# Mask addition on VectorE, maximum subtraction on GpSimd, later lags and a new order in the slots

## The chip, the cores and the metric

The program runs on one core of one Trainium2 chip. The metric is the device time of one execution in microseconds. The kernel before took 1651.64 us (median of three runs, 1651.06 to 1654.09).

## The reference

The input x is (8, 256, 128): eight batches of 256 tokens. It is layer-normalised to xn. One branch is a gated linear recurrence over time. The other, which takes nearly all the time, is six transformer layers over xn:

```python
for i in range(DEPTH):                       # 6
    x = attn_layer(shift_tokens(x), Wqkv[i], q_scale[i], k_scale[i], Wo[i]) + x
    x = ffn_layer(shift_tokens(x), ln_g[i], ln_b[i], W1[i], b1[i], W2[i], b2[i]) + x
# attn_layer: 16 heads of 64; q and k are l2-normalised, scaled and rotated (with xpos scale);
# local_attention, windows of 32 queries, each sees its own and the previous window (64 keys):
sim = jnp.einsum('bhwie,bhwje->bhwij', bq, bk2) * QK_SCALE
sim = jnp.where(mask, -jnp.finfo(sim.dtype).max, sim)   # i<j, i>j+32, or no window before
attn = jax.nn.softmax(sim, -1)
out = jnp.einsum('bhwij,bhwje->bhwie', attn, bv2)
# ffn_layer: layer norm, W1 to 2 x 341, a * gelu(gate), W2
```

The output is x + s * silu(g), with s the recurrence's result and g that of the layers.

## The kernel before

**Steps and slots.** A step is one batch in one layer; there are 48, and each has eight slots. A slot starts one unit (one of q or k, 128 tokens, 512 columns) of the current step; every other part of the work follows with a fixed lag in slots. The constants `L_...` are the lags of attention (lines 44 to 46), `F_...` those of the output projection and the feed-forward part (lines 48 and 49), and `TX` (line 50) is the slot in which the next step's input is transposed. `unit`, `quad` and `batch` (lines 70 to 90) say what is due in slot v: with lag L, a quad is due in slots with v - L even, a batch where v - L is a multiple of 8. So a lag of 31 is slot 7 of a later step and 34 is slot 2. Each engine runs its own queue in the order in which its `step` function writes it, slot after slot; semaphores tie the engines together. Nothing is reordered at run time: what stands behind a waiting instruction on its engine waits too.

**A unit's way.** TensorE projects x, split into a high and a low part, in three passes (`project`, lines 499 to 504) into one PSUM bank, `QK_ps` (QKb in the profile). ScalarE squares it (line 712). VectorE multiplies it by two rotary tables into a buffer `t12` (line 882) and TensorE may only then write the bank again (`wait(pe, t12_done, g)`, line 516). GpSimd adds the two products (line 1052, "addition"). VectorE sums the squares (line 891) and finds 1/sqrt with a chain of eight small operations (lines 926 to 939, "Newton"), twice a step. GpSimd scales by it (line 1027, "scale"), TensorE transposes (line 544), and ScalarE copies to QT or KT (line 721). V goes through the same kind of projection into the second half of the score banks (line 574), to `v_tok` (line 752), and by 30 DMAs a step, issued by SyncE, into the layout of P.V (line 425).

**A quad's way** (four head pairs' tiles, 128 x 512 values, every second slot). TensorE writes the mask into two banks, as a bf16 product of identity and mask (line 554), and adds 64 small score products (line 561). VectorE takes the maximum (line 910) and subtracts it (line 915) into E. ScalarE takes the exponential (line 727), VectorE the sum and its reciprocal (lines 900 and 904), GpSimd normalises (line 1034). TensorE transposes (line 582, into the first of the score banks), ScalarE copies (line 737), 64 products make P.V (line 636) and ScalarE copies them to OT (line 766).

**The rest of a batch.** Output projection in four pieces (line 531), residual sum (line 867), three DMAs that shift the tokens (lines 412 to 414), statistics (lines 945 and 949), layer norm on GpSimd (lines 1041 to 1047, four operations), transpose (line 610), scale and shift (line 759), W1 in three chunks (lines 662 and 663), gelu (line 772), product (line 957, "hidden"), W2 (line 601), residual sum (`finish`, line 965). ScalarE's gelu and exponential need different tables, so it loads a table twice a step.

**A new layer.** Every eighth step the weights change: SyncE loads six blocks, ScalarE rounds them (`round_weights`) and GpSimd subtracts to get the low part (`split_weights`, line 1009). VectorE rebuilds the rotary tables (line 854).

**The end.** After the last step y, which was saved to DRAM, is loaded back and transposed, silu is taken (line 779), and VectorE does a product and a sum for each of eight batches (lines 975 and 977), each followed by its store.

Of the kernel before, what the change touches and what calls it, by code (L numbers as in the profile page):

```python
# [9 lines left out]
BF16 = mybir.dt.bfloat16  # L10
# [5 lines left out]
P = 128  # L16
# [24 lines left out]
Y_BACK = STEPS * SLOTS + 19  # L41
# [127 lines left out]
def gated_mix_kernel(nc, x, rec_w, rec_b, wqkv, wo, w1, w2, params, qk_scales, consts, y_spill, out):  # L169
    with ExitStack() as ctx:  # L170
# [9 lines left out]
        ident_bf = sb("ident_bf", [P, P], BF16)  # L180
        mask_bf = sb("mask_bf", [P, 4 * KEYS], BF16)
# [50 lines left out]
        y_back = V[:, 1, 0:4, :].rearrange("p a b -> p (a b)").rearrange("p (b n) -> p b n", b=B)  # L232
# [43 lines left out]
        zeroed = sem("zeroed")  # L276
        s_ready, max_done, sub_done, exp_done = sem("s_ready"), sem("max_done"), sem("sub_done"), sem("exp_done")
# [62 lines left out]
        def _(sp):  # L340
# [57 lines left out]
            def step(s, par, b_):  # L398
                for v in range(SLOTS):
                    if LEAD <= s < LEAD + (DEPTH - 1) * B:  # L400
                        load_layer(s, v, b_)
                    if s * SLOTS + v == Y_SLOT:
# [28 lines left out]
            sp.wait_ge(y_saved, 16)  # L431
            sp.wait_ge(o_ready, QUADS)
            sp.dma_start(y_back, y_spill).then_inc(in_y, 16)
            sp.dma_start(x_tok, x.rearrange("b (t p) d -> p (b t) d", p=P)).then_inc(in_x2, 16)
# [8 lines left out]
        def _(pe):  # L443
# [53 lines left out]
            pe.wait_ge(set_dve, 4)  # L497
# [8 lines left out]
            def step(s, par, b_):  # L506
                for v in range(SLOTS):
                    g = s * SLOTS + v
                    if live(g, UNITS):
# [9 lines left out]
                    for k in range(QPS):  # L519
                        f, pr = batch(s, par, v, F_WO + k)  # L520
                        if f is not None:
                            if k == 0:
                                if pr == 0:
                                    wait(pe, in_wo, (f // B + 1) * 16)
                                n = begun(s, v, F_W1)
                                wait(pe, hid_done, (n - 1) * NCH + 2)
                            wait(pe, o_evac, f * QPS + k + 1)
                            for h in (2 * k, 2 * k + 1):
                                for t in range(NT):

                                    mm = pe.matmul(BANK_WO[:, D * t:D * (t + 1)], OT[:, pr, h, P * t:P * (t + 1)],  # L531
                                                   wo_sb[:, h, :], start=(h == 0 and t == 0), stop=(h == HP - 1),
                                                   skip_group_check=True)
                            if k == QPS - 1:
                                mm.then_inc(wo_ready, 1)

                    recurrence(in_fill(s, v, 0))

                    u, vv, st, pr = unit(s, par, v, L_TR)
                    if live(u, UNITS):  # L540
                        wait(pe, qk_norm, u + 1)
                        wait(pe, tr_evac, u)
                        for i in range(4):
                            mm = pe.transpose(VT_ps[:, P * i:P * (i + 1)], t12[:, vv, P * i:P * (i + 1)], ident)  # L544
                        mm.then_inc(tr_ready, 1)

                    a, k, st, pr = quad(s, par, v, L_S)
                    if live(a, QUADS):
                        if k % 2 == 0:
                            wait(pe, tr_evac, st * SLOTS + 4 * (k // 2 + 1))  # L550
                        wait(pe, pt_evac, pt_units(s, v))
                        wait(pe, v_evac, v_units(s, v - 1, L_V))
                        for p in range(2):
                            pe.matmul(S2[:, p, 0:4 * KEYS], ident_bf[:, :], mask_bf[:, :], start=True, stop=False,  # L554
                                      skip_group_check=True)
                        for ct in range(4):
                            hp, tile = 2 * k + ct // 2, ct % 2
                            for w in range(WPT):
                                tok = P * tile + WIN * w
                                for p in range(2):  # L560
                                    mm = pe.matmul(S2[WIN * w:WIN * (w + 1), p, KEYS * ct:KEYS * (ct + 1)],  # L561
                                                   QT[64 * p:64 * (p + 1), 0, hp, tok:tok + WIN],
                                                   KT[64 * p:64 * (p + 1), pr, hp, tok:tok + KEYS],
                                                   start=False, stop=ct == 3, skip_group_check=True)
                        mm.then_inc(s_ready, 1)

                    u, vv, st, pr = unit(s, par, v, L_V)
                    if live(u, UNITS) and vv % 2 == 0:
                        c = vv // 2
                        if c % 2 == 0 and st % B == 0:  # L570
                            wait(pe, lo_done[4 + c // 2], st // B + 1)
                        wait(pe, v_evac, v_units(st, vv, 0) - 1)
                        wait(pe, sub_done, s_units(s, v))
                        project(V_ps, pr, c % 2, V_COLS[c // 2]).then_inc(v_ready, 1)

                    a, k, st, pr = quad(s, par, v, L_PT)
                    if live(a, QUADS):
                        wait(pe, p_norm, a + 1)
                        wait(pe, sub_done, upto(a + 2, QUADS))
                        wait(pe, pt_evac, a)  # L580
                        for ct in range(4):
                            mm = pe.transpose(PT_ps[:, P * ct:P * (ct + 1)], E[:, k, P * ct:P * (ct + 1)], ident)  # L582
                        mm.then_inc(pt_ready, 1)

                    if v == TX and live(s + 1, STEPS):

                        wait(pe, ff_final, s + 2 - B)
                        wait(pe, ff_final, begun(s, v, F_W2))
                        wait(pe, xn_done, begun(s, v, F_XT))
                        for t in range(NT):  # L590
                            mm = pe.transpose(BANK_TX[:, P * t:P * (t + 1)], xt[:, (s + 1) % B, t, :], ident)
                        mm.then_inc(tx_ready, 1)

                    f, pr = batch(s, par, v, F_W2)
                    if f is not None:
                        if f % B == 0:
                            wait(pe, in_w2, (f // B + 1) * 16)
                        wait(pe, hid_done, (f + 1) * NCH)
                        for t in range(NT):
# [527 lines left out]
```

## Time and profile before

| | us |
|---|---|
| median of three runs | 1651.64 |
| the profiled execution | 1658.21 |
| its span, first to last instruction | 1656.4 |
| TensorE busy | 1570.9 (95%) |
| VectorE busy | 1419.4 (86%) |
| GpSimd busy | 1233.0 (74%) |
| ScalarE busy | 1110.8 (67%) |

The granted TensorE clock is 0.988 on average and full in all slices of the steady part. A row of the order of time gives the start in microseconds, the duration, engine and line, operation, operands, count, and in brackets the idle time before it with what ended it. Ends of matmuls are modelled, so the distance between two starts says more than the duration. POOL is GpSimd, DVE VectorE, ACT ScalarE, PE TensorE.

### The profile page before, as it was taken

How to read it: one execution, taken by the hardware profiler on the slowest of the kernel's cores; microseconds unless marked ns; L12 is line 12 of the kernel's file. 1: busy time of each engine (PE TensorE's matmuls, PEld its weight loads, DVE VectorE, ACT ScalarE, POOL GpSimd, SP SyncE). 2: the span in 40 equal slices, each digit the busy share in tenths (PEclk: the TensorE clock that was granted, in tenths of full speed). 3: DMA queues.
4: the chain of work that ended last, by engine and by line, in shares of the span. 5: the costliest groups of instructions: out<-in, count | busy, mean ns of one | idle time of the engine just before them, and what ended most of it. 6: DMA issues, size and time to landing. Idle time of an engine off the chain costs nothing.

```text
span 1656.4 us, 75425 instructions
## 1 busy us (share of the span) xinstructions
PE 1570.9 (95%) x31996; PEld 1315.8 (79%) x31996; DVE 1419.4 (86%) x2757; ACT 1110.8 (67%) x1980; POOL 1233.0 (74%) x1200
## 2 busy tenths in 40 slices
PE   5889999999999999999999999999999999999996
PEld 3467888788888788888888888788888878888875
DVE  5788999899889888989988988989899988989952
ACT  4266767777767776777766767776677776676762
POOL 2478788877778877777887777788777888777841
PEclk9799999999999999999999999999999999999997
DMA  3132223333223323222333322333322333322322
GB/s 112 28 96 69 68 72 85 86 83 81 69 69 84 90 66 94 70 69 72 96 76 75 86 68 69 93 79 82 82 68 70 95 79 79 81 69 66 74 58 80
DMA packets 109743, 127.96 MB, mean 77 GB/s; under 512 B 52065, under 2 KB 55649, under 8 KB 109153
## 3 DMA queue, kind: packets, MB, share of 16 engines
q1 hardware_dynamic: 109408, 123.13, 29.5%
q8 instruction: 256, 4.19, 1.1%
q14 instruction: 79, 0.64, 0.1%
HBM read 20.27 MB, written 2.10 MB: 14 GB/s over the span
## 4 chain that ended last, share of the span: by engine, by line
PE 61%; DVE 12%; ACT 11%; issue 8%; POOL 6%; DMA 1%; SPq 1%; DVEq 0%; POOLq 0%
PE F L531 10%; PE O L636 9%; PE VTb L544 7%; PE S L561 6%; PE QKb L502 6%; PE F L601 4%; PE QKb L504 4%; PE QKb L503 4%; DVE t L882 3%; ACT L772 3%; PE S L582 3%; DVE mx L910 2%; ACT hid L772 2%; POOL t L1052 2%; PE S L554 2%
## 5 line engine op out<-in xcount | busy, mean ns | idle before, releaser
L1052 POOL TENSOR_TENSOR t<-t 128x512 f32<-128x512 f32 x384 | 492.6, 1283 | 187.1 <-DVE t L882 173.8
L882 DVE TENSOR_TENSOR t<-QKb,table 128x1024 f32<-128x1024 f32 x384 | 468.4, 1220 | 62.1 <-ACT sq L712 60.0
L1027 POOL TENSOR_TENSOR t<-t,rn 128x512 f32<-128x512 f32 x384 | 401.9, 1047 | 128.7 <-DVE rn L939 128.7
L712 ACT ACTIVATE sq<-QKb 128x512 f32<-128x512 f32 x384 | 231.4, 603 | 231.9 <-PE QKb L504 226.6
L636 PEld LDWEIGHTS O<-PT,V 64*64 64x64 f32 x12288 | 198.8, 135 | 57.8 <-issue 55.8
L636 PE MATMUL O<-PT,V 64*64 64x32 f32 x12288 | 218.7, 221 | 16.0 <-DVE rn L939 16.0
L891 DVE TENSOR_REDUCE ss<-sq 128x16 f32<-128x1024 f32 x192 | 232.0, 1208 | 0.0
L544 PE MATMUL VTb<-cst,t 128*128 128x128 f32 x1536 | 231.0, 273 | 0.2
L531 PEld LDWEIGHTS F<-wo_sb,OT 128*128 128x128 f32 x1536 | 202.1, 193 | 16.3
L1034 POOL TENSOR_TENSOR E<-E,rs 128x512 f32<-128x512 f32 x192 | 200.7, 1045 | 14.6 <-DVE rs L904 14.6
L544 PEld LDWEIGHTS VTb<-cst,t 128*128 128x128 f32 x1536 | 185.8, 141 | 31.3 <-POOL t L1027 3.0
L531 PE MATMUL F<-wo_sb,OT 128*128 128x128 f32 x1536 | 204.6, 277 | 0.0
L502 PE MATMUL QKb<-w_hi,x_hi 128*128 128x512 f32 x384 | 194.7, 507 | 10.0 <-DVE t L882 9.3
L561 PE MATMUL S<-KT,QT 64*32 64x64 f32 x12288 | 167.2, 224 | 6.1 <-issue 6.1
L561 PEld LDWEIGHTS S<-KT,QT 64*32 64x32 f32 x12288 | 135.0, 105 | 46.9 <-issue 46.8
L910 DVE TENSOR_REDUCE mx<-S 128x8 f32<-128x512 f32 x192 | 131.7, 686 | 38.9 <-PE S L561 37.0
L721 ACT COPY KT<-VTb 128x512 f32<-128x512 f32 x192 | 112.2, 585 | 72.1 <-PE VTb L544 72.1
L721 ACT COPY QT<-VTb 128x512 f32<-128x512 f32 x192 | 113.4, 591 | 67.9 <-PE VTb L544 67.9
L504 PE MATMUL QKb<-w_hi,x_lo 128*128 128x512 f32 x384 | 152.9, 398 | 0.0
L503 PE MATMUL QKb<-w_lo,x_hi 128*128 128x512 f32 x384 | 152.6, 397 | 0.0
L915 DVE TENSOR_TENSOR E<-S,mx 128x512 f32<-128x512 f32 x192 | 132.8, 692 | 6.6
L900 DVE TENSOR_REDUCE sm<-E 128x8 f32<-128x512 f32 x192 | 129.9, 676 | 5.6 <-ACT E L727 5.5
(152 smaller groups left out, 2775.9 us busy)
## 6 DMA issues: line engine op xcount, KB each, us to landing
V<-v_tok SPq DMA_DIRECT2D x1440, 64.0 KB, 2.0
w_raw<-in_wqkv SPq DMA_DIRECT2D x36, 256.0 KB, 3.3
wo_sb<-in_wo SPq DMA_DIRECT2D x6, 512.0 KB
xs<-xm SPq DMA_DIRECT2D x48, 64.0 KB
xs<-xm SPq DMA_DIRECT2D x48, 63.5 KB
w_sb<-in_w SPq DMA_DIRECT2D x6, 341.0 KB, 3.4
w_sb<-in_w SPq DMA_DIRECT2D x6, 192.0 KB, 3.4
y_spill<-OT SPq DMA_DIRECT2D x1, 1024.0 KB, 4.3
```

Source lines behind the costliest of these rows:

```text
L502: pe.matmul(out_, hi, w_hi[:, col:col + 512], start=True, stop=False)
L504: return pe.matmul(out_, lo, w_hi[:, col:col + 512], start=False, stop=True)
L531: mm = pe.matmul(BANK_WO[:, D * t:D * (t + 1)], OT[:, pr, h, P * t:P * (t + 1)], wo_sb[:, h, :], start=(h == 0 and t == 0), stop=(h == HP ...
L544: mm = pe.transpose(VT_ps[:, P * i:P * (i + 1)], t12[:, vv, P * i:P * (i + 1)], ident)
L561: mm = pe.matmul(S2[WIN * w:WIN * (w + 1), p, KEYS * ct:KEYS * (ct + 1)], QT[64 * p:64 * (p + 1), 0, hp, tok:tok + WIN], KT[64 * p:64 * (p ...
L636: mm = pe.matmul(O2[64 * c:64 * (c + 1), p, WIN * w:WIN * (w + 1)], V[64 * p:64 * (p + 1), pr, w, hp * DH:(hp + 1) * DH], PT[64 * p:64 * ( ...
L712: act.activation(sq[:, v % 4, :], QK_ps, ACT.Square).then_inc(sq_done, 1)
L721: act.copy(to[:, pr, 4 * half:4 * half + 4, at:at + P], VT_ps.rearrange("p (i q) -> p i q", i=4)).then_inc(tr_evac, 1)
L882: dve.tensor_tensor(t12[:, v:9 + v % 4:8 + v % 4 - v, :].rearrange("p c (h d) -> p c h d", h=8), QK_ps.rearrange("p (h d) -> p h d", h=8). ...
L891: dve.tensor_reduce(ss[:, vv // 4, 8 * (vv % 4):8 * (vv % 4) + 16], sq[:, vv % 4:vv % 4 + 2, :].rearrange("p a (h d) -> p (a h) d", h=8), ...
L1027: pool.tensor_tensor(w, w, rn[:, vv // 4, 8 * (vv % 4):8 * (vv % 4 + 1)].unsqueeze(2) .to_broadcast([P, 8, DH]), ALU.mult).then_inc(qk_nor ...
L1052: pool.tensor_tensor(w, w, t12[:, 8 + v % 4, :].rearrange("p (h c d) -> p h c d", h=8, c=2)[:, :, ::-1, :], ALU.add).then_inc(add_done, 1)
```

## The change

- The mask product and its bf16 operands are gone. The scores are written directly (`start=True`). VectorE adds the mask, an fp32 tile in SBUF, to the scores into E, and takes the maximum of E. GpSimd subtracts the maximum, one slot later (`L_SUB = 12`). V's projection and the transposes of P wait for the addition instead of the subtraction.
- Lags: exponential 12 to 13, normalisation 13 to 14, transpose of P 14 to 16, P.V 16 to 18, V 6 to 8, and the batch lags by one to four slots. `TX` goes from 4 to 7.
- The order inside a slot changes on every engine. TensorE: transposes of q and k first, then (slot 7) the transpose of the next input, the projection, the rest, scores last. VectorE: statistics, hidden chunks, residual sum and Newton ahead of the rotary product, then mask addition and maximum, exponential sum, square sum. ScalarE: exponential last. GpSimd: scale, normalisation, layer norm, subtraction, weight split, addition.
- The drain: y is loaded into `sq` and x into its tile while the last steps still run; silu and the two closing operations of the first six batches are done in slots 404 and 406 of the count, those of the last two at the end.
- The three passes of the projections stay.

```diff
-Y_BACK = STEPS * SLOTS + 19
+Y_LOAD, X_LOAD = STEPS * SLOTS + 4, STEPS * SLOTS + 8
+EARLY, GATED, MIXED = B - 2, STEPS * SLOTS + 20, STEPS * SLOTS + 22
+Y_BACK = STEPS * SLOTS + 21
-L_V = 6
-L_S, L_EXP, L_NORM, L_PT, L_PV = 11, 12, 13, 14, 16
-F_WO, F_MID, F_SH, F_ST, F_NM, F_XT, F_AFF = 21, 24, 24, 27, 28, 29, 29
-F_W1, F_GEL, F_HID, F_W2, F_END = 32, 32, 33, 35, 36
-TX = 4
+L_V = 8
+L_S, L_SUB, L_EXP, L_NORM, L_PT, L_PV = 11, 12, 13, 14, 16, 18
+F_WO, F_MID, F_SH, F_ST, F_NM, F_XT, F_AFF = 22, 26, 27, 31, 31, 32, 33
+F_W1, F_GEL, F_HID, F_W2, F_END = 34, 34, 35, 37, 38
+TX = 7
...
# TensorE, scores (last in the slot)
-                        for p in range(2):
-                            pe.matmul(S2[:, p, 0:4 * KEYS], ident_bf[:, :], mask_bf[:, :], start=True, stop=False,
-                                      skip_group_check=True)
...
-                                                   start=False, stop=ct == 3, skip_group_check=True)
+                                                   start=True, stop=True)
...
# VectorE, after the rotary product
+                        dve.tensor_tensor(Ek, Sv, cst[:, C_MASK:C_MASK + 4 * KEYS]
+                                          .rearrange("p (c k) -> p c k", k=KEYS).unsqueeze(1)
+                                          .to_broadcast([P, 2, 4, KEYS]), ALU.add).then_inc(mask_done, 1)
+                        wait(dve, mask_done, a + 1)
+                        wait(dve, sub_done, a - 3)
+                        dve.tensor_reduce(mx[:, k, :], E[:, k, :].rearrange("p (c k) -> p c k", k=KEYS), AX_X, ALU.max)\
+                           .then_inc(max_done, 1)
...
# GpSimd, after normalisation and layer norm, before weight split and addition
+                    a, k, st, pr = quad(s, par, v, L_SUB)
+                    if live(a, QUADS):
+                        wait(pool, max_done, a + 1)
+                        w = E[:, k, :].rearrange("p (c k) -> p c k", k=KEYS)
+                        pool.tensor_tensor(w, w, mx[:, k, :].unsqueeze(2).to_broadcast([P, 8, KEYS]),
+                                           ALU.subtract).then_inc(sub_done, 1)
...
# VectorE, the drain
+            def mix(batches):
+                dve.wait_ge(yT_ready, 1)
+                dve.wait_ge(in_x2, 16)
+                for b in batches:
+                    dve.wait_ge(g_done, b + 1)
...
+                    if s * SLOTS + v == MIXED:
+                        mix(range(EARLY))
...
+            mix(range(EARLY, B))
```

## Rows read from the trace of the kernel before

**Rows 1.** Windows: one step; stretch, its length, each engine's busy time, clock, DMA.

```profile
1013.27:1045.01 31.74, 31.40 (x665) 26.80 (x665) 28.51 (x56) 22.43 (x41) 24.68 (x25) 1.00 0.30 72
```

**Rows 2.** Order of time, TensorE, slots 3 and 4 of a step.

```profile
1012.10 0.38 PE L554 MATMUL S<-mask_bf,ident_bf 128*128 128x256 bf16 x2
1012.41 0.86 PE L561 MATMUL S<-KT,QT 64*32 64x64 f32 x64
1013.20 1.60 PE L601 MATMUL F<-w_sb,hid 128*128 128x128 f32 x12
...
1014.56 0.47 PE L502 MATMUL QKb<-w_hi,x_hi 128*128 128x512 f32 x1
...
1015.35 0.60 PE L544 MATMUL VTb<-cst,t 128*128 128x128 f32 x4
1015.70 0.48 PE L502 MATMUL S<-w_hi,x_hi 128*128 128x512 f32 x1
```

**Rows 3.** Order of time, TensorE, slot 0 to slot 1.

```profile
1000.87 0.60 PE L662 MATMUL F<-xc,w_sb 128*128 128x256 f32 x2
...
1002.69 1.14 PE L636 MATMUL O<-PT,V 64*64 64x32 f32 x64
1003.75 0.50 PE L502 MATMUL QKb<-w_hi,x_hi 128*128 128x512 f32 x1
```

**Rows 4.** Order of time, VectorE, slots 1 to 3.

```profile
1005.40 1.23 DVE L882 TENSOR_TENSOR t<-QKb,table 128x1024 f32<-128x1024 f32 x1 [1.05 <-ACT sq L712]
...
1007.86 0.18 DVE L926 TENSOR_SCALAR O<-ss 128x32 f32<-128x32 f32 x1
...
1009.57 1.22 DVE L882 TENSOR_TENSOR t<-QKb,table 128x1024 f32<-128x1024 f32 x1
1010.71 1.21 DVE L891 TENSOR_REDUCE ss<-sq 128x16 f32<-128x1024 f32 x1
1011.84 0.68 DVE L900 TENSOR_REDUCE sm<-E 128x8 f32<-128x512 f32 x1
1012.55 0.20 DVE L904 RECIPROCAL rs<-sm 128x8 f32<-128x8 f32 x1
...
1013.02 1.21 DVE L882 TENSOR_TENSOR t<-QKb,table 128x1024 f32<-128x1024 f32 x1
1014.15 0.68 DVE L910 TENSOR_REDUCE mx<-S 128x8 f32<-128x512 f32 x1
1014.86 0.69 DVE L915 TENSOR_TENSOR E<-S,mx 128x512 f32<-128x512 f32 x1
```

**Rows 5.** Waits: who waited, for whom, total us, times, longest.

```profile
PE O L636 <- DVE rn L939: 16.0, 47, 0.4
```

**Rows 6.** Groups, shapes apart: busy us, mean ns, idle before.

```profile
L554 PE MATMUL S<-mask_bf,ident_bf 128*128 128x256 bf16 x384 | 73.3, 273 | 2.3 <-ACT v_tok L752 2.2
...
L854 DVE TENSOR_TENSOR table<-cst,scales 128x256 f32<-128x256 f32 x12 | 13.7, 1179 | 0.0
```

**Rows 7.** Order of time, GpSimd, slots 4 to 6.

```profile
1016.55 0.20 POOL L1041 TENSOR_TENSOR rstd<-ln,eps 128x2 f32<-128x2 f32 x1
...
1019.19 1.28 POOL L1052 TENSOR_TENSOR t<-t 128x512 f32<-128x512 f32 x1
1020.43 1.05 POOL L1027 TENSOR_TENSOR t<-t,rn 128x512 f32<-128x512 f32 x1
1021.43 1.05 POOL L1034 TENSOR_TENSOR E<-E,rs 128x512 f32<-128x512 f32 x1
1022.44 1.27 POOL L1052 TENSOR_TENSOR t<-t 128x512 f32<-128x512 f32 x1
```

**Rows 8.** Order of time, ScalarE, slot 2.

```profile
1009.02 1.28 ACT L727 ACT_TABLE_LOAD   x1
1010.31 0.63 ACT L727 ACTIVATE E<-E 128x512 f32<-128x512 f32 x1
```

**Rows 9.** Order of time, VectorE, the last residual sum.

```profile
1647.39 0.42 DVE L965 TENSOR_TENSOR xt<-F,xm 128x256 f32<-128x256 f32 x1 [1.70 <-PE F L601]
```

More of the change, by code:

```diff
@@ L567, in step @@
+                    recurrence(in_fill(s, v, 0))
+                    f, pr = batch(s, par, v, F_HID)
+                    if f is not None:
+                        ff_w1(f, pr, [2])
                     u, vv, st, pr = unit(s, par, v, L_V)
@@ L572, in step @@
                         wait(pe, v_evac, v_units(st, vv, 0) - 1)
-                        wait(pe, sub_done, s_units(s, v))
+                        wait(pe, mask_done, s_units(s, v))
                         project(V_ps, pr, c % 2, V_COLS[c // 2]).then_inc(v_ready, 1)
[L576 to L599, printed above, removed]
-                            for r_ in range(NCH):
-                                mm = pe.matmul(BANK_W2[:, D * t:D * (t + 1)], hid[:, r_, P * t:P * (t + 1)], w2_sb[:, r_, :],
-                                               start=(r_ == 0), stop=(r_ == NCH - 1))
-                        mm.then_inc(w2_ready, 1)
                     f, pr = batch(s, par, v, F_XT)
@@ new lines, in step @@
+                    f, pr = batch(s, par, v, F_W2)
+                    if f is not None:
+                        if f % B == 0:
+                            wait(pe, in_w2, (f // B + 1) * 16)
+                        wait(pe, hid_done, (f + 1) * NCH)
+                        for t in range(NT):
+                            for r_ in range(NCH):
+                                mm = pe.matmul(BANK_W2[:, D * t:D * (t + 1)], hid[:, r_, P * t:P * (t + 1)], w2_sb[:, r_, :],
+                                               start=(r_ == 0), stop=(r_ == NCH - 1))
+                        mm.then_inc(w2_ready, 1)
@@ new lines, in step @@
+                    for k in range(QPS):
+                        f, pr = batch(s, par, v, F_WO + k)
+                        if f is not None:
+                            if k == 0:
+                                if pr == 0:
+                                    wait(pe, in_wo, (f // B + 1) * 16)
+                                n = begun(s, v, F_W1)
+                                wait(pe, hid_done, (n - 1) * NCH + 2)
+                            wait(pe, o_evac, f * QPS + k + 1)
+                            for h in (2 * k, 2 * k + 1):
+                                for t in range(NT):
+                                    mm = pe.matmul(BANK_WO[:, D * t:D * (t + 1)], OT[:, pr, h, P * t:P * (t + 1)],
+                                                   wo_sb[:, h, :], start=(h == 0 and t == 0), stop=(h == HP - 1),
+                                                   skip_group_check=True)
+                            if k == QPS - 1:
+                                mm.then_inc(wo_ready, 1)
@@ L868, in step @@
                                           ALU.add).then_inc(mid_done, 1)
-                    f, pr = batch(s, par, v, F_W2)
-                    if f is not None:
-                        hidden(f, pr, [2])
+                    if v == TX and live(s + 1, STEPS):
+                        stage_low(BANK_TX[:, 0:N], 1 - par, 2 * (s + 1))
                     f, pr = batch(s, par, v, F_HID)
```

288 lines of the change are left out of this document (140 added, 148 removed).

## The prediction

> **What bounds the kernel now.** I read the busy time of each engine in single steps first. In an undisturbed step of 31.74 us, TensorE is busy 31.40 us, VectorE 28.5, GpSimd 24.7 [rows 1]. So TensorE is the bound, VectorE is three microseconds behind and GpSimd seven. Then the order of time on each engine. The starts of TensorE's instructions follow each other without a hole: a Q/K projection takes 0.8 us from start to the next start, four transposes 0.35, two mask products 0.31, the 64 score products 0.79, the W2 group 1.36 [rows 2], W1's first two chunks 1.82, the 64 products of P.V 1.06 [rows 3]. VectorE also runs without a hole from slot 1 to slot 7: rotary product 1.13 to 1.14, square sum 1.13, maximum 0.71, exponential sum 0.71 [rows 4]. The table of waits has one wait of TensorE inside the steps worth naming: P.V on VectorE's Newton chain, 16.0 us in 47 waits [rows 5], which is 0.35 a step.
>
> Three engines are coupled in every slot. The Q/K projection has one PSUM bank. ScalarE squares it, then VectorE multiplies it by the tables, then TensorE may write it again. From the start of the projection (1003.75) to that of the rotary product (1005.40) go 1.65 us [rows 3, 4], and the product lasts 1.22, so no slot can be shorter than about 2.9 us.
>
> **The change, part by part.** (a) The mask product goes: four times 0.31 us a step [rows 2], 1.24 in all (the group of 384 is busy 73.3 us [rows 6], but the starts show the true price, some 60 us over 48 steps). A gap of about 0.1 before the scores, where the array changes shape, I take to stay: 0.4 back. (b) The Newton chain is ahead of its slot's work now, two slots before its reader, so the 0.35 wait goes. TensorE's own work becomes 31.74 - 1.24 + 0.4 - 0.35 = 30.55 us a step. Both ends: 30.15 without the gaps.
>
> (c) VectorE loses maximum and subtraction (0.71 and 0.6) and gets an addition and a maximum. The addition has the subtraction's shape and one PSUM input, so 0.69 and, with the maximum waiting on it, 0.71. The maximum is the exponential sum's shape on the same tile, 0.6 to 0.71. Net +0.0 to +0.1 an item, 29 us a step; the other end is (h).
>
> (d) GpSimd gets four subtractions of the shape of the normalisation, 1.00 us apart [rows 7]: 24.7 + 4.0 = 28.7 us a step. The nearest rows bound it: 0.69 if it ran as on VectorE [rows 4], 1.24 if it ran as its two-tensor addition [rows 7].
>
> The row says that GpSimd takes 1.05 for what VectorE does in 0.69, a ratio of 1.5 [rows 4, 7]. The Trainium skill (GPSIMD Engine Reference, 4.1 Engine selection) calls elementwise work with two inputs about 2 times slower there and advises against the move; by that ratio a subtraction would take 1.38 and two of them would make the chain below 0.7 longer a step. The row is milder than the rule.
>
> (e) No engine's sum is over 30.6, so sums alone promise 1.2 us a step. What decides is the order. Call K3 the start of the projection in slot 3 and add up along the new queues:
>
> K3 to the rotary product of slot 3: 1.65. To that of slot 4, VectorE does the product 1.13, mask addition 0.71, maximum 0.6, exponential sum 0.71, reciprocal 0.12: 3.27. But the sum waits for an exponential. In slot 3 ScalarE does square (ends K3 + 1.62), copy (2.1), gelu of the third chunk (0.47, to 2.57), table load 1.28 and exponential 0.63 [rows 8], so to K3 + 4.4, where VectorE would have asked at 1.65 + 2.44 = 4.1. So 3.6. In the kernel before, the load lay in slot 2, beside other work.
> To the product of slot 5: product 1.13, square sum 1.13, third hidden chunk 0.35 (reciprocal and chunk are 0.47 together), Newton 1.71, all in front of it now: 4.32 [rows 4].
> K3 to K6 is then 1.65 + 3.6 + 4.32 + 1.27 = 10.85, while TensorE's own work in these three slots is 2.75 (projection 0.8, W1's third chunk 0.8, scores with gap 0.85, transposes 0.35) + 3.5 + 3.4 = 9.7. So TensorE stands 1.1 us a step near slot 5: slots 4 and 5 are VectorE's heaviest pair and TensorE's lightest.
>
> (f) From the end of slot 5's product (1.22 after its start) GpSimd has no hole any more. Addition 1.24, scale 1.0, normalisation 1.0, subtraction 1.0, addition 1.24 (slot 6); scale 1.0, layer norm 2.64, addition 1.24 (slot 7: layer norm lands in the slot before an even one); scale, normalisation, subtraction, addition 4.24 (slot 0); scale 1.04 (slot 1). Sum 15.6 to 15.7 [rows 7]. This last scale is what the transposes of slot 2 need, and they are now **ahead** of that slot's projection in TensorE's queue, where before they came behind it: 0.4 more. So K2 of the next step is 1.22 + 15.7 + 0.4 = 17.3 after slot 5's product. TensorE alone would be there after 1.27 + (30.55 - 9.7 - 5.25) = 16.9.
> K2 to K3 is pure TensorE: projection 0.8, V projection 0.8, P.V with gap 1.15, transposes 0.4, W1 1.7, transposes 0.4: 5.25.
>
> (g) Sum of the ring: 1.65 + 3.6 + 4.32 + 17.3 + 5.25 = 32.1, and 32.2 with 0.05 us of semaphore latency at the GpSimd hand-overs. Against 31.74 it is **+0.45 a step**. Layer norm takes part from the fourth step on, so 44 steps: +20 us.
>
> (h) Does the mask addition suffer from GpSimd? VectorE's product of two SBUF tensors (the table, 128x256) took 1.18 us on average [rows 6], against 0.42 for the same width from PSUM [rows 9]. The Trainium skill (GPSIMD Engine Reference, 8. Key points) says that the two engines share their SBUF interfaces when VectorE has two SBUF inputs. The mask addition has one (scores are in PSUM), like the rotary product, whose 1.22 does not move. By that rule nothing is added; I take nothing, and +0.8 an addition as the other end.
>
> (i) At five layer changes GpSimd also splits six weight blocks, 1.24 each, and the table pair costs VectorE 2.4. Before, GpSimd had seven spare microseconds a step for it; now it has three, and two of the splits (slots 6 and 7) are in the chain of (f). The kernel before already pays some 3 us a change; I add 0.5 each, 2.5 us, with 0 and 7 each (all six exposed) as ends.
>
> (j) Drain. The last sum of the last batch starts at 1647.39 [rows 9], 9.0 us before the end. Six batches less behind it save about 4.5. But these six pairs of operations, 0.79 each, stand in front of the last batch's statistics in VectorE's queue, and the 16 transposes of y in front of W2 of the batch before: some 3 back. Two slots more of depth and no masks cancel. I take -2, ends -8 and +4. The loads of y and x issued earlier on SyncE pass between V moves and cost an issue each, nothing. Two copies at the start go: -0.5.
>
> **Sum.** 1656.4 + 20 + 2.5 - 2.5 = 1676.4 in terms of the profiled span; that execution took 1658.21, and the median of the runs is 1651.64. The difference of +20 goes to the median: **1672 us**.
>
> **The rivals.** *TensorE's order binds, the saving arrives* (the other side): if the waits at slots 3 to 5 and the transposes of slot 2 are met in time, the step is 30.55 and the time 1651.6 - 1.19 x 46 = 1597. For it: no engine's sum exceeds 30.6, and the softmax chain has two slots more from scores to P.V. Against it: the VectorE piece of 10.85 is made of measured distances. It decides from a K3 to K6 of at most 9.7. Chance 0.16.
> *Only the VectorE piece binds*: GpSimd's last scale is on time (0.4 us of a sum of thirteen terms would do). Then the step is 10.85 + 5.25 + 15.6 = 31.7, or 31.35 if the exponential isn't late: 1651 to 1635, middle 1643. Chance 0.22, a good half of it below 1648.3.
> *Shared interface*: the mask addition is 0.8 longer beside GpSimd. One lies in the ring: 33.0 a step, +55, 1707. The unmoved 1.22 of the rotary product speaks against it. With fully exposed splits at the layer changes (+35) it makes the upper case, chance 0.12.
> *The forecast*: 0.50, by itself 1655 to 1690.
>
> **Numbers.** The measurement tells 0.2%, 3.3 us. Faster: 0.16 and 0.15 of the second rival, and 0.02 of the forecast: 0.33. Same: 0.09. Slower: 0.58. The range 1612 to 1697 leaves out most of the first rival and half of the upper case.
>
> **What would show it.** In the profile after: L554's group gone; subtraction on GpSimd near 1.05 us x192; GpSimd 28 to 29 us busy in a step; a wait of TensorE's transposes on GpSimd's scale in slot 2 and of its projection on the rotary product in slot 6; the exponential sum waiting on ScalarE once a step; steps of 32.2 us. Steps of 30.6 with TensorE at 99% would make it wrong, as would GpSimd with holes in slots 6 to 0.

## The result and the profile after

The changed kernel took 1679.37 us (median of four runs, 1677.83 to 1681.67) against 1652.16 us (1651.06 to 1654.09) for the kernel before on the same chip: a ratio of 1.0161, 95% interval 1.0145 to 1.0177. It is slower, by 1.6%. The forecast was 1672, inside a range of 1612 to 1697.

The profiled execution took 1681.67 us with a span of 1679.9, at a mean granted clock of 0.984. The span grew by 23.5 us. To see where, I cut both spans at the starts of the first rotary product of each step. "Extra" is what 43 steps took above 43 times the median step; in after all of it is at the five layer changes, in before 15.7 of the 22.4. "Last step's part" goes from the first to the last rotary product of the last step, and "drain" from the start of the last rotary product to the end.

| us | before | after | difference |
|---|---|---|---|
| up to and with the first four steps | 160.4 | 160.2 | -0.2 |
| 43 steps at the median step | 43 x 31.75 | 43 x 32.25 | +21.5 |
| extra over those steps | 22.4 | 20.8 | -1.6 |
| last step's part | 27.7 | 28.4 | +0.7 |
| drain | 80.7 | 83.8 | +3.1 |

One step of after, in the same form as [rows 1] (stretch, its length, busy time of TensorE, its weight loads, VectorE, ScalarE, GpSimd, granted clock, DMA share, GB/s):

```profile
1015.84:1048.07 32.23, 30.95 (x659) 25.78 (x658) 28.68 (x56) 22.02 (x40) 28.53 (x29) 1.00 0.29 70
```

TensorE lost 0.45 us of busy time and the step became 0.5 longer. GpSimd went from 24.7 to 28.5. No engine is busy for the whole step, so the order decides. First what the chain of work that ended last is made of, in after (shares of the span by engine):

```profile
POOL 58%; PE 23%; ACT 7%; issue 6%; DVE 5%; DMA 0%; SPq 0%; POOLq 0%; DVEq 0%
```

The new groups of after (busy time, mean ns of one, idle time before):

```profile
L1064 POOL TENSOR_TENSOR E<-E,mx 128x512 f32<-128x512 f32 x192 | 201.4, 1049 | 0.0
L941 DVE TENSOR_REDUCE mx<-E 128x8 f32<-128x512 f32 x192 | 131.7, 686 | 6.6
L936 DVE TENSOR_TENSOR E<-S,cst 128x512 f32<-128x512 f32 x192 | 130.9, 682 | 12.6 <-PE S L648 12.6
```

The subtraction costs 1.05 us, as its neighbour in [rows 7]. The mask addition costs 0.68. No subtraction falls into the same time as a mask addition in this trace, but GpSimd's other operations do: the mask additions that lie wholly beside GpSimd's work take 0.68, the three that lie beside none 0.69. So GpSimd does not slow it, and the shared-interface rival is out.

Now the ring of one step, engine by engine. A ring is a chain of waits that runs through several engines and comes back, one step later, to where it began; no step can be shorter than the longest ring. K2, K3 and K6 are the starts of the projections of slots 2, 3 and 6. TensorE, from the transposes of slot 2 to the projection of slot 6:

```profile
1015.43 0.66 PE L520 MATMUL VTb<-cst,t 128*128 128x128 f32 x4 [0.44 <-POOL t L1040]
1015.84 0.48 PE L508 MATMUL QKb<-w_hi,x_hi 128*128 128x512 f32 x1
...
1021.05 0.48 PE L508 MATMUL QKb<-w_hi,x_hi 128*128 128x512 f32 x1
...
1029.06 1.60 PE L609 MATMUL F<-w_sb,hid 128*128 128x128 f32 x12 [0.55 <-DVE hid L966]
...
1031.91 0.50 PE L508 MATMUL QKb<-w_hi,x_hi 128*128 128x512 f32 x1
```

VectorE, slots 3 to 5:

```profile
1022.65 1.23 DVE L919 TENSOR_TENSOR t<-QKb,table 128x1024 f32<-128x1024 f32 x1 [0.76 <-ACT sq L721]
...
1025.44 0.69 DVE L946 TENSOR_REDUCE sm<-E 128x8 f32<-128x512 f32 x1 [0.24 <-ACT E L769]
...
1026.28 1.21 DVE L919 TENSOR_TENSOR t<-QKb,table 128x1024 f32<-128x1024 f32 x1
...
1030.63 1.22 DVE L919 TENSOR_TENSOR t<-QKb,table 128x1024 f32<-128x1024 f32 x1
```

GpSimd, from the product of slot 5 to the scale of the next slot 1:

```profile
1031.94 1.30 POOL L1071 TENSOR_TENSOR t<-t 128x512 f32<-128x512 f32 x1 [1.22 <-DVE t L919]
...
1039.54 1.58 POOL L1058 TENSOR_SCALAR xn<-xs,ln,rstd 128x128 f32<-128x128 f32 x2
...
1046.55 1.06 POOL L1040 TENSOR_TENSOR t<-t,rn 128x512 f32<-128x512 f32 x1
```

The rows show four distances: K2 to K3 5.21 us (forecast 5.25), K3 to the rotary product of slot 3 1.60 (1.65), the products of slots 3, 4 and 5 at 3.63 and 4.35 from each other (3.6, 4.32). GpSimd has no idle time between the first and the last of its rows. That block starts 1.31 after the start of slot 5's product and is 15.7 us long (forecast 15.6 to 15.7).

The waits that the change made or ended (total us, times, longest):

```profile
PE VTb L520 <- POOL t L1040: 40.7, 62, 1.5
PE F L609 <- DVE hid L966: 24.6, 41, 2.2
DVE sm L946 <- ACT E L769: 13.4, 45, 2.8
PE QKb L508 <- DVE t L919: 8.5, 11, 2.3
```

The wait of [rows 5] is gone. The second one here was in no term of my sum: W2 stands in TensorE's queue right before the scores and the projection of slot 6, and waits for the third hidden chunk. It hides a wait of the projection behind it (which would have been for the rotary product of 1030.63), so it costs nothing by itself.

### The profile page after: what moved, and what is told of

Same layout as the page of the kernel before. It is cut to its first block, busy times and chain, and to the rows that moved or that the text cites. A ratio compares the mean times of both kernels' runs of the same rounds, so it can differ in the third digit from the quotient of the medians.

```text
span 1679.9 us, 75038 instructions
## 1 busy us (share of the span) xinstructions
PE 1548.8 (92%) x31612; PEld 1273.9 (76%) x31612; DVE 1418.0 (84%) x2755; ACT 1096.7 (65%) x1982; POOL 1418.7 (84%) x1392
## 4 chain that ended last, share of the span: by engine, by line
POOL 58%; PE 23%; ACT 7%; issue 6%; DVE 5%; DMA 0%; SPq 0%; POOLq 0%; DVEq 0%
POOL t L1071 18%; POOL t L1040 14%; POOL E L1047 9%; POOL E L1064 8%; POOL xn L1058 4%; PE O L577 3%; ACT L769 3%; PE VTb L520 3%; PE F L665 2%; PE F L666 2%; POOL rstd L1054 2%; POOL w_lo L1022 2%; PE S L599 2%; DVE sm L946 2%; ACT E L769 2%
## 5 line engine op out<-in xcount | busy, mean ns | idle before, releaser
L1040 POOL TENSOR_TENSOR t<-t,rn 128x512 f32<-128x512 f32 x384 | 402.6, 1049 | 0.0
L520 PE MATMUL VTb<-cst,t 128*128 128x128 f32 x1536 | 242.3, 280 | 41.1 <-POOL t L1040 40.7
L520 PEld LDWEIGHTS VTb<-cst,t 128*128 128x128 f32 x1536 | 173.1, 141 | 70.7 <-POOL t L1040 52.9
L624 PEld LDWEIGHTS F<-wo_sb,OT 128*128 128x128 f32 x1536 | 196.4, 194 | 7.9
L1064 POOL TENSOR_TENSOR E<-E,mx 128x512 f32<-128x512 f32 x192 | 201.4, 1049 | 0.0
L508 PE MATMUL QKb<-w_hi,x_hi 128*128 128x512 f32 x384 | 185.7, 484 | 14.3 <-DVE t L919 8.5
L754 ACT COPY OT<-O 128x512 f32<-128x512 f32 x192 | 113.6, 591 | 65.6 <-PE O L577 65.0
L936 DVE TENSOR_TENSOR E<-S,cst 128x512 f32<-128x512 f32 x192 | 130.9, 682 | 12.6 <-PE S L648 12.6
L941 DVE TENSOR_REDUCE mx<-E 128x8 f32<-128x512 f32 x192 | 131.7, 686 | 6.6
```

What stands on the lines that cost most here:

```text
L508: pe.matmul(out_, hi, w_hi[:, col:col + 512], start=True, stop=False)
L1040: pool.tensor_tensor(w, w, rn[:, vv // 4, 8 * (vv % 4):8 * (vv % 4 + 1)].unsqueeze(2) .to_broadcast([P, 8, DH]), ALU.mult).then_inc(qk_nor ...
L1064: pool.tensor_tensor(w, w, mx[:, k, :].unsqueeze(2).to_broadcast([P, 8, KEYS]), ALU.subtract).then_inc(sub_done, 1)
```

## Experiments

All ratios are against the kernel before, run on the same chip. Line numbers in an experiment's rows are those of its own kernel.

### 1. TensorE: projection first

```diff
 # TensorE, slot
-   transposes of q and k (waits for GpSimd's scale)
    projection of the slot's unit (waits for the rotary product)
+   transposes of q and k
```

> The changed kernel with one move: on TensorE the four transposes of a slot come after its Q/K projection, as in the kernel before, not ahead of it. No work changes. Theory A (a ring through GpSimd sets 32.23 us a step: the last scale of the full stretch, in slot 1, holds the transposes of slot 2 and with them the projection of slot 2): the 0.44 us wait in slot 2 goes, and a transpose group and a projection (1.2 us) leave the ring, so the next ring decides, the one through VectorE (10.86 from slot 3 to slot 6, 20.9 of TensorE's own): 31.75 a step, in all about 1657 us. Theory B (the step is longer because VectorE's piece and the late exponential alone bind, GpSimd is only busy): no change, 1679. Theory C (contention makes items longer): no change.

Measured: 1664.94 us, ratio 1.0068 (1.0053 to 1.0083). The span fell by 17.3, to 1662.6, but the median step only from 32.25 to 32.06. That is 8 of the 17 us. Another 12 are extra, 8.8 in place of 20.8: the layer changes got cheap. The first four steps took 3 more. Theory A has the direction, but it gave 31.75 a step and 1657. The transposes' place was worth less in the ring than I said, since another wait came up behind it (total, times, longest):

```profile
PE QKb L508 <- DVE t L919: 50.3, 106, 2.5
```

In after it was 8.5 us in 11 waits. With the projection earlier, the mask addition also waits for scores that are now later relative to it (32.6 us in 75 waits).

### 2. Subtraction on 4 of 64 keys

```diff
-  w = E[:, k, :].rearrange("p (c k) -> p c k", k=KEYS)
-  pool.tensor_tensor(w, w, mx[...].to_broadcast([P, 8, KEYS]), ALU.subtract)
+  w = E[:, k, :].rearrange("p (c k) -> p c k", k=KEYS)[:, :, 0:4]
+  pool.tensor_tensor(w, w, mx[...].to_broadcast([P, 8, 4]), ALU.subtract)
```

> The changed kernel, but GpSimd's subtraction of the maximum touches 4 of 64 keys a row only, so most of the softmax's shift is left out; every queue and wait stays. Theory A (ring through GpSimd): two subtractions of 1.0 leave a ring of 32.2, so it falls to 30.5 and the VectorE ring of 31.75 decides: 31.75 a step, 1657 us. Theory B (VectorE's piece binds): no change, 1679. If GpSimd were the only bound, 30.5 a step and about 1605.

Measured: 1647.99 us, ratio 0.997 (0.9956 to 0.9983); step 31.64, drain 81.4. The group shrank from 1049 to 242 ns and nothing else was touched:

```profile
L1064 POOL TENSOR_TENSOR E<-E,mx 128x32 f32<-128x32 f32 x192 | 46.5, 242 | 0.0
```

Four subtractions are 3.2 us a step shorter together, and the step is 0.6 shorter. So the ring did pass through GpSimd, and the next ring lies 0.6 below it. Theory A had 31.75 a step and 1657; the run is 9 us below that, by the step and by an extra of 15.8 in place of 20.8.

### 3. The new operations in the old order

The kernel before, with its lags, its order in the slots and its drain; mask product and VectorE's subtraction out, mask addition, maximum and GpSimd's subtraction in.

```diff
 # on the kernel before
-  mask product (TensorE); maximum, subtraction (VectorE)
+  mask addition, maximum (VectorE); subtraction (GpSimd, after the rotary addition)
```

> The kernel before, with its lags, its order in the slots and its drain, and only the operations changed: no mask product, VectorE adds the mask and takes the maximum, GpSimd subtracts it, directly behind the addition of the same slot. Theory A (order, not work, costs the time): VectorE has no hole from slot 1 to slot 7 (22.4 us), then 1.3 to the next projection, 6.2 of TensorE's work to slot 1 and 1.65 back to VectorE: 31.5 a step, and about 1640 us. Theory B (moving work onto GpSimd and VectorE costs more than the mask product saved, in any order): at or over 32.2 a step, 1675 or more.

Measured: 1686.72 us, ratio 1.0203 (1.0186 to 1.022); step 32.17, extra 38.2, drain 76.3. I expected a gain and the rival had it. ScalarE in this run:

```profile
1011.86 0.63 ACT L725 ACTIVATE E<-E 128x512 f32<-128x512 f32 x1 [1.28 <-POOL E L1058]
...
1013.81 0.62 ACT L710 ACTIVATE sq<-QKb 128x512 f32<-128x512 f32 x1
```

The exponential stands ahead of three copies and the next square in ScalarE's queue, so its wait for the subtraction makes the square late, the rotary product after it and the projection (49.4 us in 71 waits). Against this run, the lags, the new order and the new drain of the change buy 17 us at the layer changes, and lose 7.5 of them in the drain and 3 in the steps. The step is as long either way, within 0.1. **In both of these orders the step waits for the subtraction on GpSimd**, but by different paths: here the exponential waits for it directly (94.9 us in 71 waits), in after it is a part of a full GpSimd block. That no order could hide it is not shown; run 9 below hides it.

### 4. The drain's summed mix two slots later

```diff
-EARLY, GATED, MIXED = B - 2, STEPS * SLOTS + 20, STEPS * SLOTS + 22
+EARLY, GATED, MIXED = B - 2, STEPS * SLOTS + 20, STEPS * SLOTS + 24
```

> The changed kernel; VectorE closes the first six batches two slots later (408 instead of 406), so the last batch's statistics stand ahead of them. Theory A for the drain (the six pairs of operations, 4.8 us, hold the statistics and so the last layer norm, and TensorE stood 8.6 us and fell in clock): 4 to 5 us less, 1675, steps unchanged. Rival: the shift DMAs or the y transposes hold the last batch: no change within 1 us.

Measured: 1675.3 us, ratio 1.0134 (1.0119 to 1.0149), with an unchanged step (32.24) and a drain of 78.6 in place of 83.8, as theory A had it. VectorE in the drain, first after, then this run:

```profile
1651.56 0.42 DVE L883 TENSOR_TENSOR xm<-F,xt 128x256 f32<-128x256 f32 x1 [8.29 <-PE F L624]
...
1658.83 0.41 DVE L977 TENSOR_TENSOR xt<-S,xt 128x256 f32<-128x256 f32 x1
...
1663.59 0.48 DVE L872 BATCH_NORM_STATS2 ln<-xs 128x6 f32<-128x128 f32 x2
...
1675.62 0.42 DVE L986 TENSOR_TENSOR xt<-F,xm 128x256 f32<-128x256 f32 x1 [1.70 <-PE F L609]
```

```profile
1650.17 0.42 DVE L883 TENSOR_TENSOR xm<-F,xt 128x256 f32<-128x256 f32 x1 [6.32 <-PE F L624]
...
1657.44 0.48 DVE L872 BATCH_NORM_STATS2 ln<-xs 128x6 f32<-128x128 f32 x2
...
1658.06 0.42 DVE L977 TENSOR_TENSOR xt<-S,xt 128x256 f32<-128x256 f32 x1
...
1670.36 0.42 DVE L986 TENSOR_TENSOR xt<-F,xm 128x256 f32<-128x256 f32 x1 [1.70 <-PE F L609]
```

In after, six pairs (4.8 us, from 1658.83 to 1663.59) stand ahead of the last batch's statistics: from the last residual sum of attention to that of the feed-forward part go 24.1 us. Here the pairs come behind the statistics and fill VectorE's wait for gelu, and it is 20.2, as in the kernel before (1627.07 to 1647.39 [rows 9], 20.3).

### 5. The next layer's value weights two slots earlier

```diff
-W_ISSUE = [3, 4, 7, 8, L_V + 5, L_V + 7]
+W_ISSUE = [3, 4, 7, 8, L_V + 3, L_V + 7]
```

> The changed kernel with one number changed: the load (and with it the split into high and low halves) of the next layer's value weights is issued two slots earlier (slot 4 of the last batch in place of slot 6 of the list's own numbering). Theory A (the layer changes): in the changed kernel the value projection of a new layer waits 1.6 us for the low half of the weights on GpSimd, and in the 8 us after that the granted clock is 0.68, 0.50 and 0.96, with three of five changes 2.7 to 4.4 us longer than a plain step. With the split done earlier there is no wait, the clock stays at 1.0, and the extras over 43 plain steps fall from 21.6 to 10 to 13 us: 1668 to 1671 us, ratio to before about 1.011. Theory B (the extras are GpSimd's own split work of 6 x 1.3 us a change, added to a ring that passes through GpSimd, wherever it stands): the time stays at 1679 within 2 us.

Measured: 1667.7 us, ratio 1.0095 (1.008 to 1.011); extra 7.9 in place of 20.8 (I had 10 to 13), step 32.25. At each of its five layer changes after has this wait, here at the first (order of time, TensorE):

```profile
321.32 0.39 PE L509 MATMUL QKb<-w_lo,x_hi 128*128 128x512 f32 x1
...
323.55 0.80 PE L508 MATMUL S<-w_hi,x_hi 128*128 128x512 f32 x1 [1.61 <-POOL w_lo L1022]
324.14 0.63 PE L509 MATMUL S<-w_lo,x_hi 128*128 128x512 f32 x1
```

A matmul of 0.39 takes 0.63 behind it. The windows of after say why (clock is the third figure from the end): at the first change it falls to one half, at the third it does not.

```profile
322.00:326.00 4.00, 2.45 (x21) 1.73 (x25) 3.23 (x5) 1.64 (x3) 4.00 (x5) 0.68 0.23 68
326.00:330.00 4.00, 4.00 (x68) 3.94 (x65) 1.51 (x8) 1.17 (x2) 3.96 (x4) 0.50 0.14 35
847.80:851.80 4.00, 4.00 (x86) 3.61 (x86) 2.61 (x7) 1.73 (x3) 4.00 (x4) 1.00 0.07 17
```

The same stretch with the weights earlier:

```profile
322.00:326.00 4.00, 3.98 (x83) 3.35 (x83) 3.93 (x6) 2.50 (x5) 4.00 (x5) 1.00 0.30 82
```

What the wait of 1.6 us adds to its step is 1.2 us where the clock stays full, and 4.2, 2.7 and 4.4 at the three changes where it falls. Beside it a change costs 1.5 us, and in this run it is 1.6 at each of the five. The rival (GpSimd's split work itself) is out: it is still done.

The kernel before has the same wait at each of its five changes, only shorter, 1.06 to 1.11 us, and its clock stays at 1.00 behind all five. The first of them, and the 4 us around it:

```profile
314.70 0.50 PE L502 MATMUL S<-w_hi,x_hi 128*128 128x512 f32 x1 [1.08 <-POOL w_lo L1009]
```

```profile
313.10:317.10 4.00, 2.92 (x76) 2.29 (x74) 3.83 (x9) 2.07 (x4) 4.00 (x5) 1.00 0.33 95
```

The waits of run 1 (1.12 to 1.16) and of runs 2 and 6 (0.8) don't lower it either. Run 4 has after's wait of 1.6 us, and there the clock falls at the first, third and fifth change, in after at the first, fourth and fifth.

### 6. Layer norm's pass on 8 of 128 columns

```diff
-  pool.tensor_scalar(xn[:, t, :], xs[:, t, :], ln2[...], rstd[...], ALU.subtract, ALU.mult)
+  pool.tensor_scalar(xn[:, t, 0:8], xs[:, t, 0:8], ln2[...], rstd[...], ALU.subtract, ALU.mult)
```

> The changed kernel with GpSimd's pass of the second layer norm done on 8 of 128 columns (the rest of its output is a constant set at the start, so the output is not the reference's); what waits for it and what it waits for stay. Theory A (the ring of a step goes through GpSimd's unbroken 15.7 us, in which this pass has 1.54): GpSimd's part falls by about 1.3 us a step, to below VectorE's own ring, which then decides as it did with the subtraction left out: 31.6 to 31.7 a step in place of 32.23, total 1648 to 1656. Theory B (the pass stands beside the ring, only the subtraction in it): 32.2 a step, 1677 to 1680.

Measured: 1646.6 us, ratio 0.9965 (0.9952 to 0.9978); step 31.60. Here the rest of the pass's output holds 0.5 from the start of the program. The two passes fell from 799 to 401 ns each, 0.8 us a step and not the 1.3 I wrote. That was enough: the ring through GpSimd stood only 0.6 above the next one. Half of an operation that the change didn't touch is worth 33 us here (28 of them in the steps, the rest at the layer changes and in the drain), because it lies in the unbroken block. The chain that ended last:

```profile
PE 57%; DVE 14%; POOL 11%; ACT 11%; issue 6%; DMA 0%; SPq 0%; POOLq 0%; DVEq 0%; ACTq 0%
```

### 7 and 8. Five moves of order

Run 7 puts together runs 1, 4 and 5, the third hidden chunk one slot earlier, and Newton behind the mask addition; run 8 has Newton between rotary product and mask addition.

```diff
 # VectorE, slot
-   Newton, rotary product, mask addition, maximum
+   rotary product, mask addition, Newton, maximum     # run 7
+   rotary product, Newton, mask addition, maximum     # run 8
```

> The changed kernel, complete computation, with five moves of order: TensorE projects before it transposes, the inverse-norm iteration of VectorE stands after the mask addition instead of before the rotary product, the third hidden chunk is evicted one slot earlier, the next layer's value weights load two slots earlier, and the drain's summed mix is issued two slots later. Theory A (with projections first the ring goes projection, square, rotary product, and VectorE's 1.7 us iteration is inside it; taken off it, GpSimd's or TensorE's own work of about 31 us sets the step): 31.0 to 31.5 a step in place of 32.06 with the projections first alone, drain 78 to 79: 1635 to 1645, faster than before. Theory B (the mask addition and the maximum come later instead, and GpSimd's subtraction with them: the ring through GpSimd only changes its place): 32.0 a step, 1657 to 1660.

> As the run before, but the inverse-norm iteration stands between the rotary product and the mask addition, so the subtraction comes 1.7 us later, while the next projection may start as early. Theory A (only the projection's release counts): the same as the run before within 2 us. Theory B (the subtraction on GpSimd, fed by the mask addition, counts as well): 0.2 to 0.5 us a step more, 8 to 20 us above the run before.

Measured: 1731.45 us, ratio 1.0478 (1.0462 to 1.0493), and 1710.04, ratio 1.0352 (1.0335 to 1.037). Both expectations missed, and by much: steps of 33.7 and 33.3. Run 7 on GpSimd, and its new wait:

```profile
1035.82 1.04 POOL L1042 TENSOR_TENSOR t<-t,rn 128x512 f32<-128x512 f32 x1 [1.83 <-DVE rn L937]
```

```profile
POOL t L1042 <- DVE rn L937: 110.2, 86, 2.5
```

I had asked only what Newton delays on VectorE and not who reads its result. GpSimd's scale does, at the head of its slot, with everything of GpSimd behind it: 110 us of new waits on an engine that has none to spare. In run 8, Newton delays the mask addition and so the release of the score banks: the V projection waits 61.5 us in 97 waits for it. Newton ahead of the rotary product, where the change has it, is the best of the three places in these runs (32.06 in run 1). The third hidden chunk's move is in runs 7 and 8 and was not run alone, so its share in their loss is not known.

### 9 and 10. Layer norm's pass on ScalarE

The pass as an activation with scale `rstd` and bias minus mean times `rstd`, behind the exponential in ScalarE's slot; plus the edits of runs 4 and 5. Run 10 has run 1's order as well.

```diff
 # GpSimd (waits left out)
+  pool.tensor_tensor(nm, ln2[:, :, 0], minus_one, ALU.mult)
   pool.tensor_tensor(rstd, rstd, minus_half, ALU.pow)
+  pool.tensor_tensor(nm, nm, rstd, ALU.mult)
-  pool.tensor_scalar(xn[:, t, :], xs[:, t, :], ln2[...], rstd[...], ALU.subtract, ALU.mult)
 # ScalarE, after the exponential
+  act.activation(xn[:, t, :], xs[:, t, :], ACT.Identity, bias=nm[:, t:t + 1], scale=rstd[:, t:t + 1])
```

> The changed kernel, complete computation, with the second layer norm's pass moved from GpSimd to ScalarE (as xs times rstd plus minus mean times rstd, with two 128x2 operations of 0.2 us added on GpSimd), the next layer's value weights two slots earlier, and the drain's summed mix two slots later. Theory A (the ring through GpSimd's unbroken work was all of the loss of a step; the three costs add): GpSimd loses 1.54 us and gains 0.4 to 0.5, its ring is then about 31.2, so VectorE's ring of 31.6 decides as with the pass left out; 43 x 31.6 + extras 8 + drain 77 to 79 + the same start: 1634 to 1640, ratio to before 0.99 to 0.993. Theory B (ScalarE's two added passes, 0.9 us by its 128x256 rows, come in the way of a square or of an exponential that GpSimd or VectorE waits for): 31.9 to 32.1 a step, 1648 to 1656, no better than before.

> As the run before, with TensorE's projection before its transposes as well. Theory A (with projections first the step of 32.06 was set by GpSimd's ring, now 1.1 us shorter; VectorE's ring is shorter too because its rotary product is fed earlier): 31.2 to 31.5 a step, 1620 to 1632. Theory B (with projections first it is the mask addition and VectorE's order that set 32.06, which this leaves alone): 31.9 to 32.1 a step, 1648 to 1654, worse than the run before.

Measured: run 9 1635.87 us, ratio **0.9896** (0.9881 to 0.9911), faster than both kernels, and inside theory A's 1634 to 1640; step 31.60 as expected, extra 9.9 (8 expected), drain 76.0 (77 to 79). Run 10 1656.8 us, ratio 1.0029 (1.002 to 1.0037); step 32.01, theory B's step, 3 us above its time. One step of run 9, K3 to K3, and its chain:

```profile
1000.33:1031.93 31.60, 30.90 (x659) 25.81 (x658) 28.70 (x56) 22.95 (x43) 27.38 (x29) 1.00 0.30 73
```

```profile
PE 58%; DVE 16%; ACT 11%; POOL 7%; issue 7%; DMA 0%; SPq 0%; POOLq 0%; DVEq 0%; ACTq 0%
```

GpSimd's share of the chain fell from 58% to 7%. What is left is TensorE, except between K3 and K6:

```profile
1031.93 0.47 PE L509 MATMUL QKb<-w_hi,x_hi 128*128 128x512 f32 x1
...
1039.94 1.60 PE L610 MATMUL F<-w_sb,hid 128*128 128x128 f32 x12 [0.55 <-DVE hid L974]
...
1042.80 0.50 PE L509 MATMUL QKb<-w_hi,x_hi 128*128 128x512 f32 x1
```

These 10.87 us are the 10.86 of after: the piece through VectorE did not move, and has the only hole of this step. Run 10 shows that it isn't GpSimd that makes 32.06 with the projection first: with 1.1 us less on GpSimd it is 32.01, and its projections wait 54.5 us in 111 waits for the rotary product, as those of run 1 did (50.3 in 106).

### 11 and 12. The same moves on the kernel before

Run 11 has run 5's edit on the kernel before; run 12 also the pass on ScalarE as in run 9.

```diff
 # run 11, on the kernel before
-W_ISSUE = [3, 4, 7, 8, L_V + 5, L_V + 7]
+W_ISSUE = [3, 4, 7, 8, L_V + 3, L_V + 7]
```

> The kernel before the change, with the next layer's value weights loaded two slots earlier and nothing else. Theory A (the layer change costs the kernel before too, some 3.2 us at each of five, by the same late split): 1640 to 1644. Theory B (there the extras are GpSimd's and ScalarE's split work itself, wherever it stands): 1650 to 1653.

> The kernel before the change with the two moves that the kernel of 1636 us has apart from the change and the drain: layer norm's pass on ScalarE, the next layer's value weights two slots earlier. Theory A (the gain of 1636 needs the change: before it GpSimd, without the subtraction, had room for the pass, and VectorE's and TensorE's order decide): 31.7 a step as before, 1647 to 1652. Theory B (the pass on GpSimd was inside the step's ring before the change too, so the moves alone make the gain and the change adds nothing): 31.2 or less a step, 1625 to 1636.

Measured: 1649.95 us, ratio 0.9983 (0.9974 to 0.9992), the rival's figure (the kernel before has little of this loss: 2.5 us); and 1713.81 us, ratio 1.0375 (1.0357 to 1.0392), which neither theory had. ScalarE in run 12:

```profile
1018.38 0.88 ACT L734 ACTIVATE xn<-xs,nm,rstd 128x128 f32<-128x128 f32 x2 [0.33 <-POOL nm L1056]
...
1021.37 0.61 ACT L713 ACTIVATE sq<-QKb 128x512 f32<-128x512 f32 x1
```

There the exponential, and so the pass behind it, stands ahead of the copies, the casts of the next input fall in the same slot, and the square of a projection that started at 1019.19 comes at 1021.37 with no idle time before it: late by ScalarE's own queue. The rotary product then waits 0.72 and the next projection 0.43. The step is 32.96. Run 12 therefore doesn't tell whether the kernel before could gain by moving the pass to a free place; that wasn't tried. What is shown is that the change with run 9's three moves beats the kernel before by 1.0%, and that two of these moves on the old order lose.

## Why the prediction was right

Point by point, by its steps.

- **(a) to (d), the prices.** Right: subtraction 1.05, mask addition 0.68, GpSimd 28.5 a step, VectorE 28.7. TensorE's own work can't be read from after, which stands in waits; run 9's K6 to K3, with little waiting in it, is 20.73 (31.60 - 10.87) where (b) gave 30.55 - 9.7 = 20.85.
- **(e) to (g), the ring.** The five terms, forecast 1.65, 3.6, 4.32, 17.3 and 5.25, measured 1.60, 3.63, 4.35, 17.44 (1030.63 to 1048.07) and 5.21. The step is 32.23 to 32.25, forecast 32.1 to 32.2. Two slips in (e) are too small to matter: ScalarE's terms add up to 4.48 and not 4.4, TensorE's in slot 3 to 2.80 and not 2.75. Runs 2, 6 and 9 show that the GpSimd block is in the ring: they take 3.2, 0.8 and 1.1 us a step off that engine (from the subtraction, then half and all of layer norm's pass) and all come to 31.60 to 31.64. That is the second rival's step (31.35 to 31.7), so its size was right as well; it would have come true with 0.6 us a step less on GpSimd.
- **The 0.4 for the transposes ahead of the projection** in (f) is there as a place in the chain, but run 1 shows that the alternative gives back only 0.2 of it: taken as an argument for the other order it was mis-sized.
- **(h)** Right, as taken: nothing is added to the mask addition (0.68).
- **(i), layer changes.** Mis-sized, and the reason was wrong. After pays 4.1 a change, 20.8 over five. Before pays 3.1 (its other 6.7 us of extra are single steps that are 0.3 to 1.8 longer than the median). So +1.0 a change and not +0.5. It isn't exposed split work but TensorE's one wait for the value weights, 1.1 us in before and 1.6 in after, with the clock's fall behind it in three cases of five (run 5). The fall makes all of the +1.0: where the clock stays full a change costs after 2.7, less than before. The single long steps of before don't appear in after, which gives 6.7 us back; that was in no term. In these steps TensorE stands still in the middle of a group, waiting for nothing that the profile shows, as here in the step of 33.5 us:

```profile
885.12 0.41 PE L561 MATMUL S<-KT,QT 64*32 64x64 f32 x20 [1.51 <-issue]
```

Run 11's trace, of nearly the same program, has a halt of 0.24 us at these same products and 1.10 where before has its longest (1.63); after has no such halt in its steps. Their cause stays open.
- **(j), drain.** This is the step that failed: -2 forecast, +3.1 measured. The end got 4.7 shorter as forecast (4.3 from the last sum to the end, 9.0 before). "Some 3 back" was 3.7, by the pairs ahead of the statistics (run 4). And "two slots more of depth and no masks cancel" was wrong: from the last rotary product to the last batch's residual sum of attention go 55.5 us in after and 51.4 in before, 4.1 more. Run 4, which removes the first of the two and 1.3 of the second, has a drain 2.1 shorter than before.
- **From the span to the median.** The sum in terms of the span was 3.5 low. The single terms missed by more: the steps by +1.5, the last step's part (in no term) by +0.7, the drain by +5.1, the start by +0.3, and the extra by -4.1. That they nearly cancel is luck. The other 3.8 of the 7.4 us by which the forecast is low come from the profiled execution of before, 6.1 above its median, while that of after is 2.3 above.

The reason behind the direction held: the mask product was 1.2 us of TensorE's time a step by the sum in (a), and the price was four subtractions on GpSimd, two of them in a piece of 15.7 us without a hole. Giving that piece 1.1 us of room, with the moves of runs 4 and 5, turned +1.6% into -1.0% (run 9): the step's 0.65 us, 28 us in all, comes from the room, the rest from the layer changes and the drain.

## What to carry to other kernels

An engine with 11% of idle time can still be the bound, if that time lies outside the block of its work that begins with what the engine before it in the ring hands over and ends with what the next one waits for; add up that block, not the step. Then look in it for work that isn't in anybody's way elsewhere: here layer norm's pass, untouched by the change, was the cheapest thing to move. Before an operation is put later, name the readers of its result as well as what it stands in front of (runs 7 and 12).

## What the runs showed of the hardware

A TensorE wait of 1.6 us, in an otherwise full stretch, was enough to halve its granted clock in three cases of five in the same kernel, to 0.50 (1.2 of 2.4 GHz) in a 4 us stretch in which TensorE was busy for the whole time (2.45 of 4.00 in the one before it); the matmuls of 0.39 us then took 0.63. In the other two cases the same wait, with TensorE as busy around it, left the clock at 1.00; run 4 has three falls in five again, but not at the same changes. Shorter waits in the same place left it at 1.00 each time: 1.1 us in before and in run 1, five times each, and 0.8 in runs 2 and 6. So the wait of 1.6 us has two prices, here 1.2 and 2.7 to 4.4 us, and which one is paid can't be read from its length.

VectorE's mask addition (scores in PSUM, mask in SBUF) took as long beside GpSimd's work on SBUF as beside none, 0.68 and 0.69 us. The subtraction of the maximum took 692 ns on VectorE in before (scores in PSUM) and 1049 on GpSimd in after. The Trainium skill (GPSIMD Engine Reference, 4.1 Engine selection) puts two-input elementwise work at about twice VectorE's time; this pair is at 1.5.

The pass on ScalarE with scale and bias from SBUF took 0.88 us for two of 128x128, where GpSimd took 1.58.
